# Attention times values by seven quarter products, with one query half scaled per query

### What is the reference?

```python
x = L0_attn_t                                  # (16, 4096, 1024) float32
qkv = einsum('bnd,ed->bne', layernorm(x), W_qkv) + b_qkv
scores = einsum('bqd,bkd->bqk', Q, K) / sqrt(1024)
attn = softmax(scores, axis=-1)
x = x + layernorm(einsum('bqk,bkv->bqv', attn, V))
wg, wu, wd = w_gate / 127, w_up / 127, w_down / 127      # int32, hidden 3072
h = silu(layernorm(x) @ wg.T) * (layernorm(x) @ wu.T)
x = x + layernorm(h @ wd.T)
```

### What was edited?

The output stage of a block becomes two halves (`h`), each of four query tiles and two PSUM sets (`u`); a half makes two tiles of the first 512 queries and two of the second 512 by seven products of 16 matmuls per set. Keys, queries and value columns are each cut in two. The queries 512 to 1023 are multiplied by a power of two per query (`mu`), derived from sums of squares of the denominators; the denominators `acc` are scaled alike. The sums of quarters of `p` are written over `p` and into `s1`. The sums of `v` are partly stored (`vs_d`) in the projections, loaded twice per block into the place of the key ring (`vt`), and partly made and undone over `v` within the block, one quarter of `v` being loaded again (`vb_ld`). Statistics of the next input and the feed-forward weight sums move from the output stage mostly to the score rounds (the weight sums get a buffer of their own, `wpb`). `an`, `sn`, `yv_out`, `xw_out` number the semaphores' events.

```diff
@@ buffers @@
+PM = [2 * KORD[i // 2] + i % 2 for i in range(NP)]
-    ring = [sb(f"ring{i}", [128, 3584], BF16) for i in range(3)]
+    ringall = sb("ring", [128, 3 * 3584], BF16)
+    vt = ringall[:, 0:8192]
+    s1 = tq[:, 0:4096]
...
@@ values: quarters of V, sums stored once per sequence @@
+    def v_row(key, half, m):
+        return v_blk(key, half)[:, m * 512:(m + 1) * 512]
...
+        e.tensor_tensor(out=stv[k % 2][:, :], in0=v_group(0, 1, g), in1=v_group(0, 0, g), op=ALU.subtract).then_inc(vs1_set, 1)
+        e.tensor_tensor(out=v_group(0, 1, g), in0=v_group(1, 1, g), in1=v_group(0, 1, g), op=ALU.subtract).then_inc(vs3_set, 1)
...
@@ TensorE, one block: before @@
-            for j in range(8):
-                ...
-                for hf in range(2):
-                    for ki in range(32):
-                        pr, ab = ki // 2, ki % 2
-                        ti = key_pair(pr)[1 + ab]
-                        ...
-                        ins = e.matmul(out=xw[j % 2][:, hf * 512:(hf + 1) * 512],
-                                       lhsT=p[:, ti * 1024 + j * 128:ti * 1024 + (j + 1) * 128],
-                                       rhs=v[:, ti * 1024 + hf * 512:ti * 1024 + (hf + 1) * 512],
-                                       start=(ki == 0), stop=(ki == 31), skip_group_check=True)
-                ins.then_inc(av_mm, 1)
-                if j == 0:
-                    pe_den(e, s, b)
@@ TensorE, one block: after @@
+            pe_apply(e, s, b, 0)
+            pe_apply(e, s, b, 1)
+    def pe_apply(e, s, b, h):
+        blk = s * NB + b
+        if h == 0:
+            pe_a1(e, blk, h, 0)
+            pe_a1(e, blk, h, 1)
+            pe_norms(e, blk)
+            pe_a2(e, blk, h)
+            pe_a5(e, blk, h)
+            pe_den(e, s, b)
+            pe_a6(e, blk, h)
+        else:
+            pe_a5(e, blk, h)
+            pe_a1(e, blk, h, 0)
+            pe_a1(e, blk, h, 1)
+            pe_a2(e, blk, h)
+            pe_a6(e, blk, h)
+        for u in range(2):
+            pe_a7(e, blk, h, u)
+            pe_a3(e, blk, h, u)
+            pe_a4(e, s, b, h, u)
@@ -965,7 +1232,7 @@
+    def pe_a1(e, blk, h, u):
+        w = 2 * blk + h
+        o = (2 * h + u) * 128
+        if h == 0:
+            e.wait_ge(e21, blk * NP + 15 + u)
+        else:
+            e.wait_ge(z_set, xw_out(blk + 1, u) - 4)
+        for i, m in enumerate(PM):
+            if h == 0 and u == 0:
+                if i == 0:
+                    e.wait_ge(e11, blk * NP + 15)
+                elif i == 4:
+                    pe_s3(e, blk * NP + 15)
+                elif i == 8:
+                    pe_s4(e, blk * NP + 15)
+                elif i == 15:
+                    e.wait_ge(e11, blk * NP + 16)
+            ins = e.matmul(out=px[u], lhsT=p[:, k1(m) * 1024 + o:k1(m) * 1024 + o + 128],
+                           rhs=v_row(0, 0, m), start=(i == 0), stop=(i == 15),
+                           skip_group_check=True)
+        ins.then_inc(p1_mm, 1)
+    def pe_norms(e, blk):
+        e.wait_ge(mu_set, 8 * blk + 1)
+        e.wait_ge(e12, blk * NP + 15)
+        e.wait_ge(e22, blk * NP + 15)
+        e.matmul(out=pv[0], lhsT=one_m, rhs=sqs[:, 0:512], start=True, stop=True)
+        e.matmul(out=pw[0], lhsT=one_m, rhs=sqs[:, 512:1024], start=True, stop=True).then_inc(den_mm, 1)
+    def pe_a2(e, blk, h):
+        w = 2 * blk + h
+        if h == 0:
+            e.wait_ge(e21, blk * NP + 16)
+        for c in range(4):
+            if w % 8 > 0 and c % 2 == 0:
+                e.wait_ge(vb_ld[c // 2], 16 * (w - w // 8))
+            for u in range(2):
+                if c == 0:
+                    e.wait_ge(y_set, an(w, u) + 1)
+                o = (2 * h + u) * 128
+                for i in range(4 * c, 4 * c + 4):
+                    m = PM[i]
+                    t = k1(m) + 2
+                    ins = e.matmul(out=py[u], lhsT=p[:, t * 1024 + o:t * 1024 + o + 128],
+                                   rhs=v_row(1, 0, m), start=False, stop=(i == 15),
+                                   skip_group_check=True)
+                if c == 3:
+                    ins.then_inc(p2_mm, 1)
+            if c < 3:
+                ins.then_inc(a2_part, 1)
+    def pe_a3(e, blk, h, u):
+        w = 2 * blk + h
+        o = (2 * h + u) * 128
+        e.wait_ge(zb_set, an(w, u) + 1)
+        e.wait_ge(ds4_set, w + 1)
+        for i, m in enumerate(PM):
+            t = k1(m) + 2
+            ins = e.matmul(out=pv[u], lhsT=p[:, t * 1024 + o:t * 1024 + o + 128],
+                           rhs=v_row(1, 1, m), start=False, stop=(i == 15),
+                           skip_group_check=True)
+        ins.then_inc(p3_mm, 1)
+    def pe_a4(e, s, b, h, u):
+        blk = s * NB + b
+        w = 2 * blk + h
+        o = 512 + (2 * h + u) * 128
+        e.wait_ge(wb_set, an(w, u) + 1)
+        e.wait_ge(vt4_set, 2 * w + 2)
+        e.wait_ge(vt4_pool, 2 * w + 2)
+            ...
+                    pe_g1(e, 0, 0)
+            ins = e.matmul(out=px[u], lhsT=p[:, t * 1024 + o:t * 1024 + o + 128],
+                           rhs=v_row(1, 0, m), start=False, stop=(i == 15),
+                           skip_group_check=True)
+        ins.then_inc(p4_mm, 1)
+    def pe_a5(e, blk, h):
+        w = 2 * blk + h
+        e.wait_ge(ds1_set, w + 1)
+        for i in range(2):
+            e.wait_ge(vt_ld[i], 16 * (w + 1))
+        if h == 0:
+            e.wait_ge(e12, blk * NP + 16)
+            for c in range(3):
+                pe_a5_part(e, 0, 4 * c, 4 * c + 4)
+                pe_a5_part(e, 1, 4 * c, 4 * c + 4).then_inc(a5_part, 1)
+            pe_a5_part(e, 0, 12, 16).then_inc(p5_mm, 1)
+            pe_a5_part(e, 1, 12, 16).then_inc(p5_mm, 1)
+        else:
+            for u in range(2):
+                e.wait_ge(z_set, yv_out(blk + 1, u) - 4)
+                pe_a5_part(e, u, 0, 16).then_inc(p5_mm, 1)
+    def pe_a6(e, blk, h):
+        w = 2 * blk + h
+        e.wait_ge(ds2_set, w + 1)
+        for c in range(4):
+            e.wait_ge(vt2_set, 4 * w + c + 1)
+            for u in range(2):
+                ins = pe_a6_part(e, h, u, 4 * c, 4 * c + 4)
+                if c == 3:
+                    ins.then_inc(p6_mm, 1)
+    def pe_a7(e, blk, h, u):
+        w = 2 * blk + h
+        o = 512 + (2 * h + u) * 128
+        e.wait_ge(zb_set, an(w, u) + 1)
+        e.wait_ge(ds3_set, w + 1)
+        for i, m in enumerate(PM):
+            ins = e.matmul(out=px[u], lhsT=p[:, k1(m) * 1024 + o:k1(m) * 1024 + o + 128],
+                           rhs=v_row(0, 1, m), start=False, stop=(i == 15),
+                           skip_group_check=True)
+        ins.then_inc(p7_mm, 1)
@@ VectorE and GpSimd: the scale and the sums @@
+    def dve_squares(e, blk):
+        e.wait_ge(p4_mm, sn(blk * NP + 15) + 1)
+        e.memset(one_m, 1.0)
+        e.wait_ge(den_add, 32 * blk + 32)
+        e.scalar_tensor_tensor(out=sqs, in0=acc[:], scalar=SQ, in1=acc[:], op0=ALU.mult, op1=ALU.mult).then_inc(mu_set, 1)
+    def dve_q1_raw(e, blk):
+        e.wait_ge(e22, blk * NP + NP)
+        e.wait_ge(e12, blk * NP + NP)
+        e.wait_ge(p6_mm, sn(blk * NP + 15) + 1)
+        e.tensor_tensor(out=s1_all(), in0=p_part(0, 1, 0), in1=p_part(1, 1, 0), op=ALU.add).then_inc(mu_set, 1)
+    def dve_mu(e, blk):
+        k = 8 * blk
+        e.wait_ge(den_mm, 2 * blk + 1)
+        e.tensor_scalar(out=mui, in0=pv[0].bitcast(I32), scalar1=0.5, scalar2=float(127 << 23), op0=ALU.mult, op1=ALU.add).then_inc(mu_set, 1)
+        e.wait_ge(mu_set, k + 3)
+        e.scalar_tensor_tensor(out=mui, in0=pw[0].bitcast(I32), scalar=-0.5, in1=mui, op0=ALU.mult, op1=ALU.add).then_inc(mu_set, 1)
+        e.wait_ge(mu_set, k + 4)
+        e.tensor_scalar(out=mui, in0=mui, scalar1=0x7f800000, scalar2=None, op0=ALU.bitwise_and).then_inc(mu_set, 1)
+        e.wait_ge(mu_set, k + 5)
+        e.tensor_copy(out=mu, in_=muf).then_inc(mu_set, 1)
+    def dve_scale(e, blk):
+        e.wait_ge(mu_set, 8 * blk + 6)
+        e.tensor_tensor(out=s1_all(), in0=s1_all(), in1=mu_of(0), op=ALU.mult).then_inc(ds1_set, 1)
+        e.tensor_tensor(out=p_part(0, 1, 0), in0=p_part(0, 1, 0), in1=mu_of(0), op=ALU.mult).then_inc(mu_set, 1)
+        e.tensor_tensor(out=acc[:, 512:1024], in0=acc[:, 512:1024], in1=mu, op=ALU.mult).then_inc(mu_set, 1)
+    def dve_q1(e, blk):
+        e.wait_ge(p5_mm, an(2 * blk, 1) + 1)
+        e.wait_ge(ds2_set, 2 * blk + 1)
+        e.wait_ge(half_set, 3 * blk + 3)
+        e.wait_ge(mu_set, 8 * blk + 8)
+        e.tensor_tensor(out=s1_all(), in0=p_part(0, 1, 1), in1=p_part(1, 1, 1), op=ALU.add).then_inc(ds1_set, 1)
+    def dve_q3(e, blk, h):
+        w = 2 * blk + h
+        e.wait_ge(ds1_set, w + 1)
+        if h == 0:
+            e.wait_ge(mu_set, 8 * blk + 7)
+        e.tensor_tensor(out=p_part(0, 1, h), in0=p_part(0, 0, h), in1=p_part(0, 1, h), op=ALU.subtract).then_inc(ds3_set, 1)
+    def dve_q2(e, blk, h):
+        w = 2 * blk + h
+        e.wait_ge(p1_mm, an(w, 1) + 1)
```

(192 more changed lines are left out.)

525 lines of the change are left out of this document (328 added, 197 removed).

### What does the profiler show before the change?

How to read it: one execution, slowest core, us unless ns; L and a number is a source line. 1 busy time by engine, 2 the same in 40 slices (tenths; PEclk the granted TensorE clock), 3 DMA queues, 4 the chain that set the end, 5 groups by cost and what they waited for, 6 DMA issues and landing times.

```text
span 4029.1 us, 60527 instructions; the slowest of 8 cores (4021.5 to 4029.1 us)
## 1 busy us (share of the span) xinstructions
PE 3936.2 (98%) x18634; PEld 1800.6 (45%) x18634; DVE 2177.5 (54%) x3468; ACT 1389.3 (34%) x2505; POOL 234.3 (6%) x339
## 2 busy tenths in 40 slices
PE   7899999999999999999999999999999999999998
PEld 3444444444444444444444444444444444444443
DVE  5376555655555655655555446464645455454645
ACT  5465242433323350505141232323232323323231
POOL 0000000000010001010101040000000000000000
PEclk9899999999999999999999999999999999999999
DMA  8655454544545657475656654455353535454541
GB/s 211 181 195 164 152 168 154 164 150 159 160 147 140 158 143 203 143 195 163 169 185 163 212 154 164 131 150 171 116 182 106 190 114 182 120 177 133 163 147 68
DMA packets 302578, 639.39 MB, mean 159 GB/s; under 512 B 143296, under 2 KB 161728, under 8 KB 298176
## 3 DMA queue, kind: packets, MB, share of 16 engines
q1 hardware_dynamic: 256112, 476.12, 40.6%
q0 software_dynamic: 46160, 159.40, 12.6%
HBM read 472.92 MB, written 162.53 MB: 158 GB/s over the span
## 4 chain that ended last, share of the span: by engine, by line
PE 94%; DVE 2%; DMA 2%; issue 1%; ACT 1%; SPq 0%; DVEq 0%; ACTq 0%; POOL 0%; POOLq 0%
PE xw L862 22%; PE pvk L656 5%; PE pvk L629 5%; PE xw L932 4%; PE yv L913 4%; PE xw L878 4%; PE yv L894 4%; PE xw L903 4%; PE xw L922 4%; PE yv L886 4%; PE yv L755 3%; PE xw L765 3%; PE xw L738 3%; PE xw L800 3%; PE xw L789 3%; PE yv L780 3%
## 5 line engine op out<-in xcount | busy, mean ns | idle before, releaser
L862 PE MATMUL xw<-v,p 128*128 128x512 bf16 x4096 | 891.2, 379 | 0.0
L862 PEld LDWEIGHTS xw<-v,p 128*128 128x128 bf16 x4096 | 400.7, 98 | 481.5
L1434 DVE TENSOR_TENSOR xw<-xw,s 128x512 f32<-128x512 f32 x352 | 246.2, 699 | 430.0 <-PE xw L932 314.5
L1108 ACT ACTIVATE yv<-xw 128x512 f32<-128x512 f32 x352 | 204.9, 582 | 528.5 <-PE xw L878 228.1
L1428 DVE TENSOR_TENSOR yv<-xw,s 128x512 f32<-128x512 f32 x352 | 244.5, 695 | 234.0 <-PE xw L789 198.7
L1649 DVE SCALAR_TENSOR_TENSOR hact<-xw,silu 128x512 bf16<-128x512 f32 x192 | 132.8, 692 | 323.7 <-ACT silu L1257 323.7
L1451 DVE TENSOR_TENSOR acc<-acc,p 128x1024 f32<-128x1024 f32 x248 | 301.6, 1216 | 10.7 <-ACT p L1119 6.1
L1100 ACT ACTIVATE s<-yv 128x512 f32<-128x512 f32 x352 | 210.1, 597 | 184.9 <-PE yv L990 81.4
L1251 ACT ACTIVATE silu<-yv 128x512 bf16<-128x512 f32 x192 | 114.7, 597 | 367.7 <-PE yv L886 367.6
L629 PE MATMUL pvk<-wv,xq 128*128 128x512 bf16 x1024 | 231.6, 384 | 3.0 <-DVE v L1328 3.0
L656 PE MATMUL pvk<-xq,mt 128*128 128x512 bf16 x960 | 210.7, 379 | 1.1 <-ACT mt L1192 1.1
(11 more groups left out here) (186 smaller groups left out, 5363.2 us busy)
## 6 DMA issues: line engine op xcount, KB each, us to landing
ring<-wc_d SPq DMA_DIRECT2D x192, 512.0 KB, 4.2
ring<-wc_d SPq DMA_DIRECT2D x192, 384.0 KB, 3.2
ring<-kc_d SPq DMA_DIRECT2D x128, 512.0 KB, 4.8
ring<-kc_d SPq DMA_DIRECT2D x128, 384.0 KB, 3.6
tt<-t SPq DMA_DIRECT2D x64, 512.0 KB, 5.0
z_d<-tt POOLq DMA_DIRECT2D x64, 512.0 KB, 3.3
tt<-z_d SPq DMA_DIRECT2D x64, 512.0 KB, 4.1
out<-tt POOLq DMA_DIRECT2D x64, 512.0 KB, 3.2
```

Of the source, the lines that this page charges most:

```text
L862: ins = e.matmul(out=xw[j % 2][:, hf * 512:(hf + 1) * 512], lhsT=p[:, ti * 1024 + j * 128:ti * 1024 + (j + 1) * 128], rhs=v[:, ti * 1024 + ...
L1434: e.tensor_tensor(out=pw[i], in0=px[i], in1=s5[i][:], op=ALU.add).then_inc(wb_set, 1)
```

### How long did it take before?

| what | value |
|---|---|
| times of the kernel, two runs | 4032.80 and 4729.97 us (median 4381.38) |
| the profiled execution: own time / span of its slowest core | 4030.62 / 4029.1 us |
| spans of the 8 cores | 4021.5 to 4029.1 us |
| TensorE matmul busy | 3936.2 us, 98% of the span, 18634 instructions |
| VectorE busy | 2177.5 us, 54% |
| ScalarE busy | 1389.3 us, 34% |
| GpSimd busy | 234.3 us, 6% |
| DMA, mean over the span | 159 GB/s, 639.39 MB |
| chain that ended last | TensorE 94%, VectorE 2%, DMA 2% |

### What happened to the run time?

Slower: a run takes 11.6% more time than it did.

| | before | after |
|---|---|---|
| ratio of the two kernels' times | 1 | 1.1164 (95% interval 1.1096 to 1.1232) |
| median of all runs | 4201.83 us (10 runs, 4030.58 to 4729.97) | 4537.75 us (12 runs, 4481.47 to 4943.46) |
| profiled execution, own time / span | 4030.62 / 4029.1 us | 4536.41 / 4534.9 us |
| TensorE matmuls, busy | 18634, 3936.2 us | 18138, 4074.5 us |
| VectorE busy | 2177.5 us | 2849.1 us |

The medians hold executions that were disturbed on one die; the ratio doesn't. With 4033 us for the kernel before, it gives 4502 us after (4475 to 4530 by the interval): 11.6% slower. TensorE issued 496 matmuls fewer and was busy 138 us longer on the core of this page.

A forecast was written before the change was run, and what follows sets the result against it. TensorE was taken to bound the kernel: 4033 us, less 111 for saved matmuls, plus 3.5 for sums of squares and 68 for waits, gives 3993; as some waits overlap, 3985 us was predicted, range 3930 to 4055.

The forecast's parts named there:

- What bounds the kernel: Whole kernel, output stage most plainly: TensorE bounds it, busy all 100 us of a 100 us window, VectorE 51.
- The saving: Output stage: 64 fewer matmuls per block save 13.9 us each, 111 us in all; sums of squares give back 3.5.
- the waits of the output stage: Output stage: TensorE waits for VectorE at three points (about 2, 5, 1 us); with the rest 8 to 9 per block, about 68.
- GpSimd and VectorE holding each other up: Output stage: GpSimd's 40 us per block doubles, each block waits 18 us more, about 4130 us; chance of over 2% slower 0.10.
- VectorE's own load: Output stage: added sums, scale, squares and PSUM additions bring VectorE to about 80 of 98 us, in order.
- some 15 us of statistics move to the score rounds: Output stage to score rounds: some 15 us of VectorE statistics leave the stage; no cost was put on the rounds.
- the value sums landed in time: Output stage: 2 MB of value sums must land within some 12 us of the last score product; 512 KB take 4.8.
- GpSimd's scaling of 128x4096: Output stage: each such scaling takes about 7.9 us on GpSimd, just in time for the fourth product.
- one wait, at the fifth product of the second half: Output stage, second half: TensorE's fifth product waits about 5 us, its PSUM needing the third tile's normalisation.

### Why was the prediction wrong?

The prediction was 3985 us, 1.2% faster, with 3930 to 4055 us as its range; measured was a ratio of 1.1164, about 4502 us. Point by point:

- The main cause, in one sentence: while GpSimd worked on operands in SBUF, VectorE's operations with two inputs in SBUF stood still, 289 us in all, and TensorE stood for VectorE. Moving GpSimd's work to VectorE won back 227 of the 469 us between the two kernels, a load issued earlier 121, a moved normalisation on ScalarE 52.
- What bounds the kernel: TensorE, in an output stage that its matmuls filled. Right for the kernel before. The saving, 64 matmuls per block less two for the norms, about 108 us in all, was there in count (496 matmuls fewer).
- The step that failed: the waits of the output stage, put at 8 to 9 us per block with GpSimd's scalings "just in time". Measured were 145 us per stage on average against the 102.5 that the matmuls need at full clock, in block 0 34 us of waits and some 10 of lower clock. I had priced the sums on VectorE and those on GpSimd each as if the other stood still. They didn't run side by side: a VectorE operation with two inputs in SBUF, met by a GpSimd sum, stood until that was done. A 128x4096 product took 11.08 us in place of 2.29, a 128x512 one 7.43 in place of 0.68, 128x4096 sums 6.06 for 2.26, 128x2048 differences 3.79 for 1.22 and others 3.98 for 1.22; summed over their counts, 289 us, 36 per block. With GpSimd's seven instructions of a block given to VectorE, 11.7 us of work more, the stage fell from 147 to 120 us and the kernel from 4502 to 4275 us, the largest single term.
- The prediction did name this way, GpSimd and VectorE holding each other up, with 18 us per block, 4130 us and a chance of 0.10 for slower. The mechanism was right, size and chance weren't: the work moved back gave 28 us per block. I let GpSimd's 40 us double; instead VectorE, of which everything hangs, lost nearly as long as GpSimd worked, while GpSimd took 49 us for its 40.
- Could it be read beforehand? Only in part. In the kernel before, GpSimd's four sums of 11.8 us ran while VectorE had operations with a PSUM input only, 0.68 to 0.70 us long as ever. The trace held no case of the pair that the change makes, and a trace without a collision isn't one that shows there is none.
- The Trainium skill states the rule, in "SBUF — State Buffer", section "SBUF: two separate sides": VectorE and GpSimd share one pair of ports, and it is an exclusive lock, held for a whole instruction, against VectorE's two-port modes, or against two SBUF inputs while GpSimd reads SBUF. This case's traces agree: a product of 512 columns on VectorE ended at 495.14, GpSimd's scaling beside it at 494.59, and additions with a PSUM input stayed at 0.69 us throughout.
- A term read too low: VectorE's own load. The prediction came to 80 us of 98 per stage from 51 us of work in a window of 100 us; but the whole stage before lasted 117 us and held 61. With nothing holding it, VectorE had 101 us in a stage with the moved work, so 90 without. No run shows how much of the waits left over comes of these 10 us.
- The second failed step: "some 15 us of statistics move to the score rounds", taken as a gain for the output stage at no cost. In the first sequence those rounds went from 94 to 97 us to 135 to 145, 174 us in all. The queue that issues the loads had the input tile behind the load of another buffer and asked for it, in the round shown, 2.4 us before VectorE was free for it and 4.6 us before VectorE could start; VectorE stood 2 to 4 us for it ahead of an addition that TensorE's next product needs. With this load asked for one round earlier and nothing else changed, the kernel took 4381 us (-121). With ScalarE's 1.24 us normalisation also moved behind the exponentials, the rounds took 98.5 to 102 us, and the kernel with the earlier load and GpSimd's work moved fell from 4160 to 4108 us. I had put the price of the move at nothing, since VectorE had free time on average; what counted was its place in the order, just before TensorE's next operand.
- A term missing altogether: TensorE's clock. After gaps of 2.39 and 1.26 us four matmuls took 1.91 us in place of 1.03, the lower of the clock's two levels (1.2 and 2.4 GHz). In score rounds of 144.8 us, 27 us were waits, and the lower level cost 24 us (117.5 us busy for the 93.6 of the same matmuls before): a wait cost nearly twice its length. Over the whole kernel, on one core, waits grew by 382 us and the lower clock cost about 165. In the Trainium skill, "TensorE: Matmul & The Clock Gate", section "What's actually happening", the array is said to run at half rate when it has been idle and at full rate once busy; the trace agrees with the sign and the two levels. Where the gaps were shorter (1.26 us alone) the clock column read 0.97 and not 0.82.
- Right: the value sums landed in time, 2.3 us of waits in all; GpSimd's scaling of 128x4096, put at 7.9 us, took 7.8 once VectorE's turn was over; and the place of one wait, at the fifth product of the second half, put at about 5 us and found at 5.12 once GpSimd's work was moved, though its 16 matmuls then took 6.2 us for 3.6.

What is left is a loss of its own. With both causes and the normalisation mended, seven products took 4108 us, 1.9% more than eight. Its output stages sum to 944 us, against 927.5 before and 820 if all matmuls saved had counted: about 15 us per stage, 10 to 14 of waits at VectorE's hand-overs and some 4 of the clock behind them, which eats the saving of 14. With most of GpSimd's work left out and none given to VectorE, VectorE's 101 us became 92 and the stage 3 us shorter; taking 3.4 us off one wait by another order moved it on and gained nothing. So it isn't one place; whether it is VectorE's amount of work or the length of its chain of steps wasn't separated. Nor were the other remains pursued: about 20 us in the first sequence's score rounds, 7 to 17 in the second's, 13 in its projections and 9 in the feed-forward part.

### What carries over to other kernels?

Before work is split between VectorE and GpSimd, ask what both touch: here sums with two inputs in SBUF on both engines went one after the other, so the split work cost its time on both, and GpSimd's was the longer, 7.8 us where VectorE takes 2.3. When a bound engine's work is cut, price what feeds it by order and not by average: an operation moved to an engine with free time still stands in front of whatever comes next there, and a load asked for by a queue that waits in order comes as late as that queue's last wait. Each gap of a couple of us in TensorE's stream may be paid twice, by the clock.

### What did the runs show of the hardware that was not expected?

- A 128x512 f32 product of VectorE took up to 8.40 us, 0.68 alone, as it stood behind one GpSimd instruction of 10 us. The two engines took turns, instruction by instruction: GpSimd's 128x4096 scalings took 9.1 to 9.2 us on average, which is 7.8 of its own and the rest of the VectorE operation in front. VectorE lost 36 us per block in this way, GpSimd about 10.
- Even slivers on GpSimd held VectorE: beside GpSimd scalings of 128x512 a 128x4096 product took 3.24 us for 2.29. GpSimd's 128x64 differences took 1.80 us on average, but 0.30 at the shortest: the mean holds its waits behind VectorE.
- Two waits one after the other, 2.39 and 1.26 us, brought the clock down; 1.26 us alone, every second round, left four matmuls at 1.03 us.
